# A graph network kernel: places looked up while the records are made, and GpSimd makes addresses and two terms in the pass over units

**Profiler page.** The page is one execution under the profiler, slowest core; times in us unless marked ns, Lnnn a source line. Parts: engine busy times, 40 slices in busy tenths (PEclk is TensorE's granted clock), DMA queues, the critical chain, the costliest instruction groups (busy, mean ns, idle before and its releaser), DMA issues.

```text
span 20602.9 us, 439900 instructions
## 1 busy us (share of the span) xinstructions
PE 11080.5 (54%) x122242; PEld 7750.5 (38%) x122242; DVE 14823.9 (72%) x23810; ACT 4537.3 (22%) x16527; POOL 10000.1 (49%) x9911
## 2 busy tenths in 40 slices
PE   2634444444456666655553565477776577763224
PEld 1523333333334444435552455333333233332113
DVE  3845555555557777779886898899999899996007
ACT  0000000000023333323331333133331233321331
POOL 0036777777743333327760577055552355541771
PEclk9867676777655555558875888577776788875555
DMA  8001111111123333313334233322224222233444
GB/s 321 18 13 31 31 31 29 31 31 29 29 63 80 78 80 80 80 55 119 118 108 80 98 118 118 99 104 103 107 103 116 79 106 104 105 104 102 141 142 110
DMA packets 1539709, 1797.60 MB, mean 87 GB/s; under 512 B 1066442, under 2 KB 1250554, under 8 KB 1462394
## 3 DMA queue, kind: packets, MB, share of 16 engines
q1 hardware_dynamic: 1218394, 1339.64, 21.5%
q0 software_dynamic: 293936, 297.88, 4.6%
q10 hardware_dynamic: 27120, 157.58, 1.8%
HBM read 1135.91 MB, written 658.41 MB: 87 GB/s over the span
## 4 chain that ended last, share of the span: by engine, by line
issue 30%; POOL 29%; DVE 20%; PE 12%; DMA 3%; DVEq 2%; ACT 2%; ACTq 1%; SPq 0%; POOLq 0%
POOL rec_rows L579 15%; POOL msg_rows L579 12%; DVE NORM L1878 3%; PE psW L1218 3%; DVE hots L1905 3%; PE psM L1259 2%; DMA hots<-msg_rows 2%; DVE AR L1717 1%; PE psW L1115 1%; PE psW L1117 1%; POOL parts L647 1%; PE psW L1100 1%; DVE TA L1871 1%; ACTq L731 1%; DVE TYPB L1878 1%
## 5 line engine op out<-in xcount | busy, mean ns | idle before, releaser
L579 POOL DMA_INDIRECT msg_rows<-parts,DPX x4800 | 4660.9, 971 | 2292.6 <-issue 1394.0
L579 POOL DMA_INDIRECT rec_rows<-big,PUT x3224 | 3178.5, 986 | 1035.6 <-issue 982.6
L1218 PE MATMUL psW<-FW,hids 64*128 64x512 f32 x7680 | 2737.7, 791 | 619.9 <-DVE NORM L1878 447.1
L1905 DVE TENSOR_TENSOR hots<-COL1B,KD 128x2048 bf16<-128x2048 bf16 x1200 | 1432.9, 1219 | 1515.4 <-ACT KD L918 1436.7
L579 POOL DMA_INDIRECT key_rows<-keys,DPX x960 | 1134.8, 1182 | 2156.7 <-DVEq L1750 1928.9
L1871 DVE TENSOR_REDUCE TA<-NORM 128x64 f32<-128x1088 f32 x1440 | 1836.2, 1275 | 0.0
L1878 DVE TENSOR_TENSOR NORM<-psW,AR 128x1024 f32<-128x1024 f32 x1440 | 1744.2, 1216 | 47.0 <-PE psW L1218 35.4
L1192 PE MATMUL psW<-TA,hots 128*128 128x128 bf16 x11520 | 970.2, 252 | 1118.9 <-ACT TA L795 1045.7
L1259 PE MATMUL psM<-hots 128*128 128x48 bf16 x19200 | 958.7, 213 | 1090.8 <-DVE big L1893 537.8
L1037 PE MATMUL psT<-IDENTB,DHB 128*98 128x128 bf16 x3224 | 389.2, 255 | 2100.0 <-DVEq L1641 1985.6
L1850 DVE TENSOR_TENSOR hids<-psW,TB 128x512 f32<-128x512 f32 x1920 | 1302.9, 682 | 261.2 <-PE psW L1192 221.2
(11 more groups left out here) (399 smaller groups left out, 26323.7 us busy)
## 6 DMA issues: line engine op xcount, KB each, us to landing
hots<-hot_rows SPq DMA_DIRECT2D x600, 1024.0 KB
hots<-msg_rows SPq DMA_DIRECT2D x600, 384.0 KB, 3.2
hot_rows<-hots SPq DMA_DIRECT2D x240, 512.0 KB, 4.8
hids<-hid_rows SPq DMA_DIRECT2D x240, 512.0 KB
msg_rows<-parts,DPX POOLq DMA_INDIRECT x4800
rec_rows<-TB ACTq DMA_DIRECT2D x4, 16800.0 KB, 102.4
TB<-rec_rows SPq DMA_DIRECT2D x240, 280.0 KB, 4.4
hid_rows<-hids SPq DMA_DIRECT2D x240, 256.0 KB, 2.5
```

The lines of the kernel that those rows point to most:

```text
L579: return nc.gpsimd.indirect_dma_start(out=rows[:, :], out_offset=bass.IndirectOffsetOnAxis(ap=idx, axis=0), in_=slot[:, c * w:(c + 1) * w] ...
L1218: last = mm(psW[g % 2][:, b * 512:(b + 1) * 512], HT2[h][rows, g * P:(g + 1) * P], FW2[rows, :], start=True, stop=True)
L1905: v.tensor_tensor(D[s].rearrange("p (c k t) -> p c k t", c=16, t=2), pair_cols(COL1B, 16, P), pair_keys(KD[h][:, s * 16:(s + 1) * 16, :], ...
```

**Old kernel.**

| what | us |
|---|---|
| time before, median of 3 (20603.76 to 20608.83) | 20608.74 |
| the profiled execution's own time | 20604.68 |
| its span | 20602.9 |
| PE / DVE / ACT / POOL busy | 11080.5 / 14823.9 / 4537.3 / 10000.1 |
| scatters of records (L579, 3224 times), busy | 3178.5 |
| record stage, one-hots picked at L1662 (806 times) | from 1580.7 to 5690.1 |
| pass over units, one-hots made at L1717 (240 times) | from 5794.4 to 9056.5 |

**Computes.**

```python
def _L0_gnn_ref(x, edge_src, edge_dst, edge_vals):      # edges come in ordered by destination
    f = B + x * (1.0 - x / K) * (x / C - 1.0)
    xi = x[edge_src]
    xj = x[edge_dst]
    msg = edge_vals[:, None] * xi * xj / (D + E_ * xi + H * xj)     # D=5, E_=0.9, H=0.1
    return f + jax.ops.segment_sum(msg, edge_src, num_segments=n)
...
# then two relational convolutions, two steps of an edge network with a GRU, and a normalised sum,
# each a gather x[src], a product per edge and a segment_sum over dst
```

**Patch.** The place of a record's destination side is found in the record stage, for every edge, and stored in the record's field `F + 5`, where the number of its block stood. `VTAB` becomes the two halves `VOFF`; TensorE makes eight more matmuls a batch, VectorE one more multiply and one more reduce. In the pass over units `BLOCKHOT`, `OHJ` and what read them are gone. GpSimd adds the moving offset to the place, writes the addresses, and makes `XJW` (the record's row times its weight) and `DNA` (0.1 times the row plus 5), for which it waits on the load and on VectorE's reads two units back. ScalarE makes the doubled keys `SKB`, now in two buffers. The next load of a buffer no longer waits for VectorE's message, but for GpSimd's terms, the one-hots and ScalarE's copies.

```diff
-        VTAB = sb("VTAB", [P, NB])
+        VOFF = [sb(f"VOFF{i}", [P, NB], F16) for i in range(2)]
...
+        SELW = hids[:, 1088:1088 + Q * NB]
...
 # sync, pass over units
-                        hold(sp, "sp", unit_rows, u + 1)
+                        hold(sp, "sp", unit_terms, u + 1)
+                        hold(sp, "sp", unit_hot, u + 1)
                         hold(sp, "sp", unit_copied, u + 1)
                         unit_load(t + 1, s)
...
 # gpsimd, pass over units
+            pst = Steps(pool, pool_step)
             def unit_pair(t, first):
                 for s in range(2):
-                    hold(pool, "pool", unit_copied, t * 2 + s + 1)
-                    hold(pool, "pool", places_ready, t * 2 + s + 1)
+                    u = t * 2 + s
+                    rec, moving = REC2[s], GOFF[:, s * UG:(s + 1) * UG]
+                    hold(pool, "pool", unit_in[s], t * 16 + 16)
+                    if not first:
+                        hold(pool, "pool", key_put[s], t * 16 * UG)
+                        hold(pool, "pool", unit_rows, u - 1)
+                    pst.do(nc.gpsimd.tensor_tensor(WHERE[s], rec[:, :, 0, F + 5], moving, ALU.add))
+                    four = lambda a: a.rearrange("p (g q f) -> p g q f", g=UG, q=Q)
+                    pst.did(nc.gpsimd.tensor_tensor(four(XJW[s]), rec[:, :, :, 0:F], rec[:, :, :, F + 2].unsqueeze(3).to_broadcast([P, UG, Q, F]), ALU.mult))
+                    pst.did(nc.gpsimd.tensor_scalar(moving, moving, float(GC * P), None, ALU.add))
+                    pst.did(nc.gpsimd.tensor_copy(DPX[s][:, 0:UG], WHERE[s]))
+                    pst.did(nc.gpsimd.tensor_copy(DPOS[:, bass.ds(u * UG, UG)], WHERE[s]))
+                    pst.did(nc.gpsimd.tensor_scalar(four(DNA[s]), rec[:, :, :, 0:F], 0.1, 5.0, ALU.mult, ALU.add))
+                    pst.settle()
+                    pool.sem_inc(unit_terms, 1)
+                    hold(pool, "pool", unit_copied, u + 1)
                     for g in range(UG):
                         scatter(key_rows, SUB, KR[s], g, DPX[s][:, g:g + 1]).then_inc(key_put[s], 16)
...
 # scalar, pass over units
                     hold(act, "act", unit_in[s], t * 16 + 16)
                     if not first:
+                        hold(act, "act", unit_hot, u - 1)
+                    nc.scalar.copy(SKB[s].rearrange("p (g q) t -> p g q t", g=UG), REC2[s][:, :, :, F + 3].unsqueeze(3).to_broadcast([P, UG, Q, 2]))\
+                        .then_inc(unit_keys, 1)
+                    if not first:
                         hold(act, "act", attr_turned, u - 1)
...
-                        nc.scalar.copy(BLOCKHOT[s][:, g:g + 1], IDENT[:, bass.ds(blocks[s * UG + g], 1)])
...
 # tensor, record stage: in prefix(h, m, start), and its wait
+                for r in range(Q):
+                    for part in range(2):
+                        mm(psW[0][:, r * NB:(r + 1) * NB], jn[0:NB, r * P:(r + 1) * P], VOFF[part][0:NB, :], start=(part == 0), stop=(part == 1))
...
                             hold(pe, "pe", prefix_read, n0 + m)
+                            hold(pe, "pe", moves_read, n0 + m)
...
 # tensor, pass over units
-                if not start:
-                    hold(pe, "pe", places_read, u)
...
-                for g in range(UG):
-                    last = mm(psW[1][:, g * NB:(g + 1) * NB], BLOCKHOT[s][0:NB, g:g + 1].to_broadcast([NB, P]),
-                              VTAB[0:NB, :], start=True, stop=True)
-                last.then_inc(places_found, 1)
...
 # vector, record stage: in select(m), and at the chunk's end
+                        v.tensor_tensor(SELW.rearrange("p (q k) -> p q k", q=Q), psW[0][:, 0:Q * NB].rearrange("p (q k) -> p q k", q=Q),
+                                        HS[h][:, sl, :], ALU.mult).then_inc(moves_read, 1)
                         hold(dve, "dve", prefix_read, n0 + m + 1)
                         st.did(v.tensor_reduce(SEL[:, sl], SELT.rearrange("p (q k) -> p q k", q=Q), AX.X, ALU.add))
+                        hold(dve, "dve", moves_read, n0 + m + 1)
+                        st.did(v.tensor_reduce(SELV[:, sl], SELW.rearrange("p (q k) -> p q k", q=Q), AX.X, ALU.add))
...
+                    st.did(v.tensor_scalar(RC[h][:, :, F + 5], SELV[:, :], 16.0, float(-BIAS - NSUB), ALU.mult, ALU.add))
...
 # vector, pass over units: unit_hots, then unit_body
-                hold(dve, "dve", unit_in[s], t * 16 + 16)
+                hold(dve, "dve", unit_keys, u + 1)
...
-                st.do(v.tensor_copy(SKB.rearrange("p (g q) t -> p g q t", g=UG), REC2[s][:, :, :, F + 3].unsqueeze(3).to_broadcast([P, UG, Q, 2])))
...
-                st.do(v.tensor_copy(JKB, doubled(rec[:, :, 0, F + 5], UG)))
-                st.do(v.tensor_tensor(OHJ.rearrange("p (g k t) -> p g k t", g=UG, t=2), pair_cols(COL1B, UG, NB),
-                                      pair_keys(JKB, UG, NB), ALU.is_equal))
-                hold(dve, "dve", places_found, u + 1)
-                v.tensor_tensor(pr, psW[1][:, 0:UG * NB].rearrange("p (g k) -> p g k", g=UG), OHJ.rearrange("p (g k) -> p g k", g=UG), ALU.mult)\
-                    .then_inc(places_read, 1)
...
-                st.did(v.tensor_reduce(W4[:, 0:UG], pr, AX.X, ALU.add))
...
...
-                st.did(v.tensor_scalar(four(DN), xj, 0.1, 5.0, ALU.mult, ALU.add))
                 st.settle()
                 dve.sem_inc(unit_read, 1)
-                st.did(v.scalar_tensor_tensor(out=DN, in0=XI, scalar=0.9, in1=DN, op0=ALU.mult, op1=ALU.add))
-                st.did(v.tensor_tensor(four(MM), four(XI), xj, ALU.mult))
-                st.settle()
-                st.did(v.reciprocal(DN, DN))
-                st.did(v.tensor_tensor(four(MM), four(MM), rec[:, :, :, F + 2].unsqueeze(3).to_broadcast([P, UG, Q, F]), ALU.mult))
+                hold(dve, "dve", unit_terms, u + 1)
+                st.did(v.scalar_tensor_tensor(out=DN, in0=XI, scalar=0.9, in1=DNA[s], op0=ALU.mult, op1=ALU.add))
+                st.did(v.tensor_tensor(MM, XI, XJW[s], ALU.mult))
                 st.settle()
                 dve.sem_inc(unit_rows, 1)
+                st.do(v.reciprocal(DN, DN))
```

More of the change, by code:

```diff
@@ L149, in gnn_kernel @@
         KD = [sb(f"KD{h}", [P, GC * SUB, 2], BF16) for h in range(2)]
-        BLOCKHOT = [sb(f"BLOCKHOT{s}", [P, UG]) for s in range(2)]
-        SEL = sb("SEL", [P, C])
+        SEL, SELV = sb("SEL", [P, C]), sb("SELV", [P, C])
         PUT = [sb(f"PUT{h}", [P, C], I32) for h in range(2)]
@@ L154, in gnn_kernel @@
         GOFF = sb("GOFF", [P, GC])
-        W4 = sb("W4", [P, 2 * UG])
+        SPARE = sb("SPARE", [P, 2])
         ROWI, COLI = sb("ROWI", [P, 1], I32), sb("COLI", [P, P], I32)
@@ L225, in gnn_kernel @@
         XI, DN, MM, RM = (TA[:, i * 256:(i + 1) * 256] for i in range(4))
-        SKB = keys[:, 1568:1584].bitcast(BF16).rearrange("p (c t) -> p c t", t=2)
-        JKB = keys[:, 1584:1588].bitcast(BF16).rearrange("p (c t) -> p c t", t=2)
-        OHJ, PRJ = keys[:, 0:196].bitcast(BF16), keys[:, 200:200 + UG * NB]
+        SKB = [keys[:, 1568 + s * 16:1584 + s * 16].bitcast(BF16).rearrange("p (c t) -> p c t", t=2) for s in range(2)]
+        WHERE = [keys[:, 1600 + s * UG:1600 + (s + 1) * UG] for s in range(2)]
+        XJW, DNA = ([t[:, o + i * 256:o + (i + 1) * 256] for t, o in ((keys, 0), (parts, 800))] for i in range(2))
         ATC = [keys[:, 600 + s * 208:600 + (s + 1) * 208] for s in range(2)]
@@ L326, in gnn_kernel @@
             sem(n) for n in ("unit_copied", "unit_hot", "unit_turned", "hot_copied", "unit_found", "unit_read"))
-        attr_turned, attr_copied, hid_done, hid_relu, places_found, places_read, places_ready = (
-            sem(n) for n in ("attr_turned", "attr_copied", "hid_done", "hid_relu", "places_found", "places_read", "places_ready"))
+        attr_turned, attr_copied, hid_done, hid_relu = (
+            sem(n) for n in ("attr_turned", "attr_copied", "hid_done", "hid_relu"))
+        moves_read = sem("moves_read")
+        unit_keys, unit_terms, pool_step = sem("unit_keys"), sem("unit_terms"), sem("pool_step")
         unit_msg, unit_summed, unit_kept, unit_rows = (sem(n) for n in ("unit_msg", "unit_summed", "unit_kept", "unit_rows"))
@@ L624, in _ @@
             loop_pairs(pool, rec_pair)
+            pst = Steps(pool, pool_step)
             def unit_pair(t, first):
                 for s in range(2):
-                    hold(pool, "pool", unit_copied, t * 2 + s + 1)
-                    hold(pool, "pool", places_ready, t * 2 + s + 1)
+                    u = t * 2 + s
[14 more added lines that the diff above has]
+                    hold(pool, "pool", unit_copied, u + 1)
                     for g in range(UG):
                         scatter(key_rows, SUB, KR[s], g, DPX[s][:, g:g + 1]).then_inc(key_put[s], 16)
-            loop_pairs(pool, unit_pair, end=NCH)
+            pool.wait_ge(tables_made, 1)
+            loop_pairs(pool, unit_pair, pst, end=NCH)
             for s in range(2):
@@ L1020, in _ @@
```

(39 more changed lines are left out.)

**Effect.** Faster: a run takes 2.6% less time than it did.

The changed kernel takes 20079.5 us (median of 4 runs, 20075.84 to 20083.59) against 20608.79 us before: a ratio of 0.9744, 95% interval 0.9733 to 0.9756. Its profiled execution has a span of 20079.6 us, 523.3 us less than that of before.

What follows compares the result with a forecast made beforehand. The prediction took GpSimd's scatters to bound the record stage and a TensorE-VectorE ring the pass over units: 20608.7 - 588 (pass) + 46 (record stage) = 20067, say 20060 us, range 19740 to 20290.

Steps and rivals of the forecast that it cites:

- the ring: Pass over 240 units, 13.65 us apart: TensorE waits 4.1 to 4.5 us for one-hots; taking places out saves 588 us.
- The new last link of the ring: Pass over units: ScalarE's new copy of the keys ends last before the one-hots, taking about 0.3 us with its signal.
- Size of the unit: Pass over units: about 12.3 us on even and 10.1 us on odd units, 11.2 on average, 2.45 us saved each.
- the lower clock: Pass over units: first turn to hidden matmul's end takes 6.56 us, up to 1 us more where the granted clock is low.
- A higher granted clock: On the denser TensorE, a higher granted clock leads to the low end of the range, 19740 us.
- Record stage: GpSimd's scatters keep the pace, about 67 us a chunk; VectorE's added work fits its 23.0 us wait; +46 us in all.
- The added 16 us a chunk: Record stage: VectorE's second multiply and reduce add about 1.25 us in each of 13 batches; only the first chunk's 16 us shows.
- The 30 us put down to slower scatters: Record stage: 30 us added for scatters that run a little slower beside a busier VectorE.
- The strongest other side: Record stage: low-clock matmuls do not hide, a batch grows by 2.5 us, chunks reach 80 us, about 20830 us; slower: 0.05.
- VectorE's work as such: Pass over units: VectorE's work, about 7 us a unit, stays below the ring's pace.

**Why the prediction of 20060 us was right, and where its terms were off.**

The main cause of the gain: the pass over 240 units is a ring in which TensorE stands still until VectorE has made the next one-hots. Before, eight place matmuls, the picking of places and the address operations stood in between. The change takes them out. From the end of the hidden matmul (the pair of f32 matmuls with `FW`, behind which the place matmuls stood) to the next one-hots it was 4.87 us a unit on average and is 2.56 us, which is 552 us over the pass; the rest of the ring takes 8.8 us a unit as before. So the pass falls from 3262.1 to 2714.1 us, 548 us less, while the rest of the program gives 25 us back (523 us in the traces, 529 us in the measured medians). A run of the changed kernel with an unused look-up and all address and term arithmetic back on VectorE lengthened the pass by 391.7 us, 71% of the gain. The look-up alone costs 239.0 us there, GpSimd's arithmetic alone 54.1 us; together they cost 99 us more than their sum. Some 29 us of that is TensorE's clock, which gave back less with both than with the two alone together, and 46 us lie in odd units, whose wait for the one-hots grew by 3.29 us and not by 2.34 + 0.57 us. On even units, where ScalarE first reads block numbers, the wait grew by 0.16 us only, even with both.

- **The new last link of the ring.** It was forecast that ScalarE's copy of the keys would end last ahead of the one-hots, on even units behind its register reads. All 240 one-hots wait for it. With the keys made by VectorE the kernel took 19848.6 us, 0.9624 of before, and the pass was 271.5 us shorter, though VectorE had more to do.
- **Size of the unit.** 11.2 us were forecast, 11.36 measured: 588 us saved on paper, 548 in the trace. From the hidden matmul to the one-hots the forecast had 1.0 + 0.3 us on odd and 3.47 + 0.3 us on even units, and 1.34 and 3.79 us were measured; within the odd one the wait for the copy was too long and the copy with its signal too short (0.79 and 0.77 us in the pair shown). One-hots to the first turn came out at 1.64 us for 1.6. More than half of the miss of 0.16 us a unit lies in the rest, first turn to the end of the hidden matmul: 7.15 us on average, where 6.56 us and about 0.5 us for the lower clock were put down. A higher granted clock, named as the way to the low end, didn't come: 0.57 against 0.55 in the pass, with 158 of 240 pairs of hidden matmuls at the lower level against 145. VectorE (7.4 us busy a unit) and GpSimd (6.1 us) stayed below the ring, as forecast.
- **Record stage.** It was forecast that the second multiply and reduce and the eight matmuls of each batch hide behind GpSimd's scatters. They do: VectorE still waits 13.4 us a chunk for landed scatters, 23.3 before. The added 16 us a chunk was too high: the wait fell by 9.9 us, since a batch grew by 0.78 us (2.62 to 3.40 us) and not by 1.25. The two new instructions, 0.55 us each, start only 0.47 us after the ones ahead of them, and a part fills gaps that VectorE had between its dependent steps. TensorE's granted clock rose in this stage from 0.70 to 0.80; what that gave wasn't separated. The 30 us put down to slower scatters failed: their mean went from 986 to 987 ns, 5 us in all. The stage came out 17.4 us longer, not 46; 12.6 us of it come from the first chunk, whose scatters begin at 1633.8 us and not at 1621.2.
- **The strongest other side** was that a batch would grow by 2.5 us and pass GpSimd's 67 us a chunk. VectorE's multiply waits no longer for TensorE than before (159.9 against 166.8 us in 2000 us) and a batch grew by 0.78 us, so this did not happen. Its sum also began too low: a chunk of 67 us less the wait of 23 us is 44 us, not 41.
- The errors, 40 us too much gain in the pass on one side and 29 us too much cost ahead of it on the other, nearly cancel; the 7 us more behind the pass were not forecast. That the total lies 20 us from the forecast is in part luck.
- **VectorE's work as such** was not the pace: it lost 2387 - 1764 = 623 us of busy time in the pass, 2.6 us a unit, and the unit became 2.29 us shorter, a likeness that could mislead. Adding 1.66 us of look-up per unit gave +239 us ahead of the one-hots and +214 us behind them, where a VectorE-bound pass would have taken about 500 us more. So the spot alone is not the cause either: behind the one-hots the look-up makes the message late, and 119 of the 240 next one-hots then wait for the sum on TensorE. The 25 us between the two spots aren't a clean price, as the granted clock in the pass was 0.64 with the look-up ahead and 0.57 with it behind.

**What to carry to other kernels.**

Find the ring: which instruction of the next unit does the most idle engine wait for, and what stands between it and the last result. Taking work out of that stretch is worth its full time until the next link takes over, and here that link was a 0.2 us copy that had been put behind register reads of another engine, 2.4 us on every second unit. Work moved to a stage with another bottleneck is free only as far as that stage's measured slack: 23 us a chunk here, of which 10 were used.

**What the runs showed of the hardware.**

**More waiting, a higher granted clock.** When ScalarE read the block numbers twice, TensorE waited 2.36 us more on every second unit; its granted clock in the pass rose from 0.57 to 0.64, between its levels of 1.2 and 2.4 GHz, and the pair of hidden matmuls ran in about 1.1 us instead of 2.04 us on nearly every unit. Half of the added wait came back. In the changed kernel most pairs of units take 21.3 to 21.5 or 23.4 us by which level their matmuls meet, as the keys' copies on even units show (21.33 and 23.42 us apart):

```profile
6947.82 0.22 ACT L763 CAST keys<-TB 128x32 bf16<-128x32 f32 x1 [2.42 <-issue]
...
6969.15 0.22 ACT L763 CAST keys<-TB 128x32 bf16<-128x32 f32 x1 [2.42 <-issue]
...
6992.57 0.22 ACT L763 CAST keys<-TB 128x32 bf16<-128x32 f32 x1 [2.42 <-issue]
```

The Trainium skill, TensorE: Matmul & The Clock Gate, section HAM oscillation, tells how waits between bursts of matmuls bring the clock down. These runs show that in a ring with both levels a longer wait can also leave more of the matmuls at the high one; why the rhythm of bursts and waits does this was not tried.

**GpSimd holds up VectorE's casts.** In the pass over units one cast of 128 x 256 f32 to bf16 took 603 ns on average where it took 296 ns before, while GpSimd multiplied beside it. The groups are of 6000 to 8000 us, two of after and one of before:

```profile
L1772 DVE CAST parts<-TA 128x256 bf16<-128x256 f32 x177 | 106.7, 603 | 6.1
...
L641 POOL TENSOR_TENSOR keys<-TB 128x256 f32<-128x256 f32 x88 | 72.7, 826 | 6.9
```

```profile
L1774 DVE CAST parts<-TA 128x256 bf16<-128x256 f32 x146 | 43.2, 296 | 5.0
```

Of the 240 casts after the change, 224 met GpSimd's multiplication; they took 619 ns on average and ended 0.15 us after it. The 16 others took 296 ns.

With the arithmetic back on VectorE the same cast took 296 ns again. The Trainium skill, SBUF — State Buffer, section Who interferes with whom, says that a cast in a 2-port mode and a GpSimd operation take turns on one shared pair of ports, each blocked for the whole of the other's instruction; the trace agrees, with 619 against 296 ns. It lies on the message's path; what it costs the pass, where all 240 one-hots wait for ScalarE's copy, no run here shows.

**Reading register values is dear.** One read of eight block numbers on ScalarE, done twice instead of once, delayed its next instruction by 2.36 us, about 0.3 us a value, against 0.21 us for the copy behind it.
